# A fused graph-attention and FFN kernel: turning the normalised tokens by transposing DMA in place of TensorE

### What does this kernel compute?

```python
# x: (128, 64, 384) f32, adj: (128, 64, 64) f32, 12 heads of 32
def gnn(z, adj):                       # first phase, with z = layernorm(x)
    q, k, v = z @ Wq + bq, z @ Wk + bk, z @ Wv + bv      # split into 12 heads
    s = q @ k.T / sqrt(32) + beta * adj
    s = where(adj > 0, s, -9e15)
    return softmax(s) @ v
x = x + gnn(layernorm(x), adj)
x = x + ffn_block(layernorm(x))        # second phase (routing, attention, mix), third phase (MLP)
```

### What was edited?

The f32 transposes of TensorE are gone. ScalarE and VectorE now split the normalised tokens into f16 halves in their natural order (`z_high`, `z_low`, four pieces of 128x384 each a step), and the SyncE queue turns each piece by a transposing DMA, SBUF to SBUF, two for each of four tiles, so eight of 96 KB a step. The turned halves have two buffers. The first projection of a step waits for all eight. The PSUM bank that the transposes used becomes a second bank for the weighted sums, so that the sums of a tile wait for the division of the tile two before.

```diff
-        zh = a.sb("zT_high", [P, KC, TOK], F16)
-        zl = a.sb("zT_low", [P, KC, TOK], F16)
+        znh = a.sb("z_high", [P, TILES, D], F16)
+        znl = a.sb("z_low", [P, TILES, D], F16)
+        zh = a.sb("zT_high", [P, 2, KC, TOK], F16)
+        zl = a.sb("zT_low", [P, 2, KC, TOK], F16)
-        zT_ps = a.ps("zT_ps", [P, TOK])
-        o_ps = a.ps("pv_ps", [P, 512])
+        o_ps = [a.ps(f"pv_ps{n}", [P, 512]) for n in range(2)]
+        ZT = 16 * 2 * TILES
...
 # SyncE
+            def turn(s):
+                reach(sp, proj_done, NP * (s.i - 1))
+                for t in range(TILES):
+                    c = slice(P * t, P * t + P)
+                    sp.wait_ge(zl_done, TILES * s.i + t + 1)
+                    sp.dma_start_transpose(out=zh[:, s.par, :, c], in_=znh[:, t, :]).then_inc(zT_in, 16)
+                    sp.dma_start_transpose(out=zl[:, s.par, :, c], in_=znl[:, t, :]).then_inc(zT_in, 16)
...
+                if ahead.b < STEPS:
+                    turn(ahead)
+            turn(Step(0, 0))
             all_steps(body, FIRST, LAST)
...
 # ScalarE
-            def zT_high(s, k):
-                act.wait_ge(zT_done, KC * s.i + k + 1)
-                s_.copy(zh[:, k, :], zT_ps[:]).then_inc(zTh_done, 1)
+            def z_high(s, t):
+                act.wait_ge(z_done, TILES * s.i + t + 1)
+                if t == 0:
+                    reach(act, zT_in, ZT * s.i)
+                s_.copy(znh[:, t, :], z[:, t, :]).then_inc(zh_done, 1)
...
                     normalise(ah, 2)
+                    z_high(ah, 0)
+                    z_high(ah, 1)
                 if proj:
                     proj_high(nx, 5)
...
                     normalise(ah, 3)
+                    z_high(ah, 2)
+                    z_high(ah, 3)
                 if proj:
                     proj_high(nx, 7)
...
 # VectorE
-            def zT_low(s, k):
-                dve.wait_ge(zTh_done, KC * s.i + k + 1)
-                v.tensor_tensor(zl[:, k, :], zT_ps[:], zh[:, k, :], ALU.subtract).then_inc(zTl_done, 1)
+            def z_low(s, t):
+                dve.wait_ge(zh_done, TILES * s.i + t + 1)
+                v.tensor_tensor(znl[:, t, :], z[:, t, :], znh[:, t, :], ALU.subtract).then_inc(zl_done, 1)
...
                     proj_low(nx, 6)
+                if norm:
+                    z_low(ah, 0)
+                    z_low(ah, 1)
                 if main:
                     divide(s, 1)
                 if proj:
                     proj_low(nx, 7)
+                if norm:
+                    z_low(ah, 2)
+                    z_low(ah, 3)
...
 # TensorE
-            def zT(s, k):
-                if k == 0:
-                    pe.wait_ge(z_done, TILES * (s.i + 1))
-                reach(pe, zTl_done, KC * s.i + k)
-                for t in range(TILES):
-                    last = nc.tensor.transpose(zT_ps[:, P * t:P * t + P], z[:, t, P * k:P * k + P], ident[:])
-                last.then_inc(zT_done, 1)
...
             def proj(s, n):
                 reach(pe, projl_done, NP * s.i + n - 1)
+                if n == 0:
+                    pe.wait_ge(zT_in, ZT * (s.i + 1))
...
             def pv(s, t):
...
-                reach(pe, o_done, TILES * s.i + t)
+                reach(pe, o_done, TILES * s.i + t - 1)
...
             def body(s):
...
-                if turn:
-                    zT(nx, 0)
                 if main:
                     scores(s, 0)
                 if tail:
                     pT(prev, 3)
-                if turn:
-                    zT(nx, 1)
-                if tail:
                     pv(prev, 2)
-                if turn:
-                    zT(nx, 2)
```

More of the change, by code:

```diff
@@ L170, in gnn_phase @@
         p_ps = a.ps("pT_ps", [P, 2 * 512])
-        o_ps = a.ps("pv_ps", [P, 512])
+        o_ps = [a.ps(f"pv_ps{n}", [P, 512]) for n in range(2)]
         s3 = s_ps[:, 512 - KC * P:512 + KC * P].rearrange("p (j c) -> p j c", j=NJ)
         p3 = p_ps[:, 0:NJ * P].rearrange("p (j c) -> p j c", j=NJ)
-        o3 = o_ps[:, 0:HEADS * VW].rearrange("p (h c) -> p h c", h=HEADS)
+        o3 = [o[:, 0:HEADS * VW].rearrange("p (h c) -> p h c", h=HEADS) for o in o_ps]
         sem = a.sem
@@ L188, in gnn_phase @@
         pool_chain, rstd_done, xres_done = sem("pool_chain"), sem("rstd_done"), sem("xres_done")
-        z_done, zT_done, zTh_done, zTl_done = sem("z_done"), sem("zT_done"), sem("zTh_done"), sem("zTl_done")
+        z_done, zh_done, zl_done, zT_in = sem("z_done"), sem("zh_done"), sem("zl_done"), sem("zT_in")
         proj_done, projh_done, projl_done = sem("proj_done"), sem("projh_done"), sem("projl_done")
@@ L337, in normalise @@
                     act.wait_ge(rstd_done, s.i + 1)
-                    reach(act, zT_done, KC * s.i)
+                    reach(act, zl_done, TILES * s.i)
                 s_.activation(z[:, t, :], xin[:, s.par, t, :], ACT.Identity, bias=nmr[:, t:t + 1],
                               scale=rstd[:, t:t + 1]).then_inc(z_done, 1)
-            def zT_high(s, k):
-                act.wait_ge(zT_done, KC * s.i + k + 1)
-                s_.copy(zh[:, k, :], zT_ps[:]).then_inc(zTh_done, 1)
+            def z_high(s, t):
[3 more added lines that the diff above has]
+                s_.copy(znh[:, t, :], z[:, t, :]).then_inc(zh_done, 1)
             def proj_high(s, n):
@@ L369, in body @@
                 main, proj, norm, tail = 0 <= s.b < STEPS, nx.b < STEPS, ah.b < STEPS, prev.b >= 0
-                turn = 0 < nx.b < STEPS
-                if turn:
-                    zT_high(nx, 0)
-                    zT_high(nx, 1)
                 if tail:
                     pT_high(prev, 3)
-                if turn:
-                    zT_high(nx, 2)
                 if main:
@@ L419, in _ @@
                 normalise(first, t)
-            zT_high(first, 0)
+            for t in range(TILES):
+                z_high(first, t)
             for n in range(NW):
-                if n + 1 < KC:
-                    zT_high(first, n + 1)
                 act.wait_ge(scales_done, 1)
@@ L486, in divide @@
                 dve.wait_ge(pv_done, TILES * s.i + t + 1)
-                v.reciprocal(rs[:, t % 2, :], o3[:, :, HD]).then_inc(rs_done, 1)
+                v.reciprocal(rs[:, t % 2, :], o3[t % 2][:, :, HD]).then_inc(rs_done, 1)
                 dve.wait_ge(rs_done, TILES * s.i + t + 1)
                 reach(dve, x1_done, TILES * s.i + t - 1)
-                v.tensor_tensor(on[:, t % 2, :].rearrange("p (h d) -> p h d", h=HEADS), o3[:, :, 0:HD],
+                v.tensor_tensor(on[:, t % 2, :].rearrange("p (h d) -> p h d", h=HEADS), o3[t % 2][:, :, 0:HD],
                                 rs[:, t % 2, :].unsqueeze(2).to_broadcast([P, HEADS, HD]),
@@ L497, in body @@
                 main, proj, norm, tail = 0 <= s.b < STEPS, nx.b < STEPS, ah.b < STEPS, prev.b >= 0
-                turn = 0 < nx.b < STEPS
-                if turn:
-                    zT_low(nx, 0)
                 if main:
                     mask_scores(s, 0)
-                if turn:
-                    zT_low(nx, 1)
-                    zT_low(nx, 2)
                 if tail:
@@ L555, in _ @@
             v.tensor_reduce(tops[:, 1, 0:2], bst[:], AX_X, ALU.max, apply_absolute_value=True).then_inc(tops_done, 1)
-            zT_low(first, 0)
+            for t in range(TILES):
+                z_low(first, t)
             link = Links(dve, chain).link
@@ L564, in _ @@
             v.tensor_scalar(cscale[:], brec[:], TOP, None, ALU.mult).then_inc(scales_done, 1)
-            zT_low(first, 1)
             dve.wait_ge(scales_done, 1)
@@ L576, in _ @@
             link(v.tensor_tensor(onesl, cvb, ones, ALU.subtract))
-            zT_low(first, 2)
             for n in range(NW):
@@ L616, in proj @@
                     for k in range(KC):
-                        if n == 0:
-                            pe.wait_ge(zTl_done, KC * s.i + k + 1)
-                        last = three(ps[:], wh[:, w, k, c], wl[:, w, k, c], zh[:, k, :], zl[:, k, :],
+                        last = three(ps[:], wh[:, w, k, c], wl[:, w, k, c], zh[:, s.par, k, :], zl[:, s.par, k, :],
                                      k == 0, k == KC - 1)
@@ L623, in proj @@
                     for k in range(KC):
-                        last = three(ps[:, 0:D], zh[:, k, c], zl[:, k, c], wh[:, 2, k, :], wl[:, 2, k, :],
+                        last = three(ps[:, 0:D], zh[:, s.par, k, c], zl[:, s.par, k, c], wh[:, 2, k, :], wl[:, 2, k, :],
                                      k == 0, k == KC - 1)
@@ L665, in pv @@
                         c, j = slice(NODES * (h % 2), NODES * (h % 2) + NODES), KC * (h % 4 // 2) + h // 4
-                        last = three(o3[r, h, :], pth[r, t % 2, j, c], ptl[r, t % 2, j, c],
+                        last = three(o3[t % 2][r, h, :], pth[r, t % 2, j, c], ptl[r, t % 2, j, c],
                                      vh[r, s.par, t, h, :], vl[r, s.par, t, h, :], True, True)
@@ L718, in body @@
                     proj(nx, 9)
```

(2 more changed lines are left out.)

### Where does the old version spend its time?

One profiled execution on the slowest core, in us unless ns is written; L12 is line 12 of the kernel. 1 busy time (PEld: TensorE's weight loads), 2 busy tenths in 40 slices (PEclk: granted clock), 3 DMA queues, 4 the chain that ended last, 5 costly groups with the idle time before them and its releaser, 6 DMA issues. The chain is left out here.

```text
span 1965.6 us, 51154 instructions
## 1 busy us (share of the span) xinstructions
PE 1807.3 (92%) x22162; PEld 1100.0 (56%) x22162; DVE 1220.6 (62%) x2535; ACT 772.5 (39%) x1242; POOL 409.5 (21%) x473
## 2 busy tenths in 40 slices
PE   5999999999847999999999938999999999999999
PEld 2666666666524666656666624555555555555554
DVE  5777777777657666676766537555555555555554
ACT  3454555545325454554545314222222222222221
POOL 3566656566421010101001000000000000000000
PEclk9999999999858999999999978999999999999999
DMA  3112121121040121211111050111111111111100
GB/s 105 56 46 73 46 73 59 59 68 34 35 139 17 34 66 34 64 36 43 56 34 50 18 168 33 39 59 53 56 57 56 50 48 48 48 48 48 49 17 33
DMA packets 88954, 105.77 MB, mean 54 GB/s; under 512 B 25651, under 2 KB 88246, under 8 KB 88758
## 3 DMA queue, kind: packets, MB, share of 16 engines
q1 hardware_dynamic: 88758, 102.87, 16.2%
HBM read 65.11 MB, written 37.75 MB: 52 GB/s over the span
## 5 line engine op out<-in xcount | busy, mean ns | idle before, releaser
L885 ACT ACTIVATE mlp_act<-mlp_u_ps,mlp_u_bias,mlp_u_scale 128x512 f32<-128x512 f32 x192 | 149.3, 777 | 519.0 <-PE mlp_u_ps L1074 519.0
L963 DVE TENSOR_SCALAR mlp_act_high<-mlp_act,mlp_act_scale 128x512 f16<-128x512 f32 x192 | 93.3, 486 | 357.5 <-ACT mlp_act L885 271.2
L1091 PE MATMUL mlp_y_ps<-mlp_w_high,mlp_act_high 128*128 128x384 f16 x768 | 250.4, 326 | 1.3 <-DVE mlp_w_low L955 1.3
L1093 PE MATMUL mlp_y_ps<-mlp_w_high,mlp_act_low 128*128 128x384 f16 x768 | 250.4, 326 | 0.0
L1092 PE MATMUL mlp_y_ps<-mlp_w_low,mlp_act_high 128*128 128x384 f16 x768 | 250.4, 326 | 0.0
L1073 PE MATMUL mlp_u_ps<-mlp_zT_low,mlp_w_high 128*128 128x512 f16 x576 | 219.3, 381 | 0.0
L1072 PE MATMUL mlp_u_ps<-mlp_zT_high,mlp_w_high 128*128 128x512 f16 x576 | 219.3, 381 | 0.0
L1074 PE MATMUL mlp_u_ps<-mlp_zT_high,mlp_w_low 128*128 128x512 f16 x576 | 219.1, 380 | 0.0
L965 DVE SCALAR_TENSOR_TENSOR mlp_act_low<-mlp_act,mlp_act_scale,mlp_act_high 128x512 f16<-128x512 f32 x192 | 144.3, 751 | 6.9
L840 POOL TENSOR_SCALAR mlp_minus_mean<-mlp_mean_var 128x4 f32<-128x4 f32 x16 | 3.7, 234 | 660.8 <-DVE mlp_mean_var L928 660.8
L278 POOL TENSOR_TENSOR gnn_scores<-gnn_scores,gnn_row_max 128x768 f32<-128x768 f32 x64 | 94.3, 1474 | 167.7 <-DVE gnn_row_max L477 167.7
(11 more groups left out here) (347 smaller groups left out, 4860.1 us busy)
## 6 DMA issues: line engine op xcount, KB each, us to landing
gnn_x_in<-in_x_dram SPq DMA_DIRECT2D x16, 768.0 KB, 4.6
x_dram<-gnn_x_out SPq DMA_DIRECT2D x16, 768.0 KB, 4.8
mix_x_in<-x_dram SPq DMA_DIRECT2D x16, 768.0 KB, 6.2
h_dram<-mix_h_out SPq DMA_DIRECT2D x16, 768.0 KB, 4.3
mlp_h_in<-h_dram SPq DMA_DIRECT2D x16, 768.0 KB, 4.5
mlp_x_in<-x_dram SPq DMA_DIRECT2D x16, 768.0 KB, 7.0
out_dram<-mlp_out SPq DMA_DIRECT2D x16, 768.0 KB, 8.2
mlp_w_staging<-in_L_ffn_W_dram SPq DMA_DIRECT2D x6, 768.0 KB, 8.6
```

The costliest lines, as they stand in the source:

```text
L885: s_.activation(act32[:, c % 2, :], u_ps[c % BANKS][:], ACT.Gelu, bias=ubias[:, c:c + 1], scale=us[:, 0:1]).then_inc(gelu_done, 1)
L1091: mm(y, ah[:, c % RING, tk], w2h[:, c, :], start=c == 0, stop=False)
L1093: last = mm(y, al[:, c % RING, tk], w2h[:, c, :], start=False, stop=c == FC - 1)
```

### How fast was the old version?

| what | value |
|---|---|
| median of three runs | 1967.73 us |
| the profiled execution's own time | 1967.39 us |
| its span in the profile | 1965.6 us |
| TensorE matmul (PE) busy in the span | 1807.3 us, 92% |
| VectorE (DVE) busy | 1220.6 us, 62% |
| ScalarE (ACT) busy | 772.5 us, 39% |
| GpSimd (POOL) busy | 409.5 us, 21% |
| PE busy in 200 to 300 us | 97.23 us of 100 |
| DVE busy in 200 to 300 us | 77.49 us of 100 |
| ACT busy in 200 to 300 us | 51.80 us of 100 |
| granted TensorE clock in 200 to 300 us | 1.00 |

### What happened to the run time?

The kernel now needs 5.9% more time.

The changed kernel took 2083.59 us (median of five runs, 2081.35 to 2083.9), the kernel before 1966.77 us in the same set of runs. The ratio is 1.0594, 95% interval [1.0581, 1.0607]: slower by 117 us. Its profiled span is 2079.8 us, against 1965.6 us.

What follows compares the result with a forecast made beforehand. TensorE was taken as the first phase's limit, with the new transfer path deciding: minus 2.0 plus 4, about +2 us a step, 16 steps, +30 us, giving 1997 us, range 1932 to 2150 us.

Steps and rivals of the forecast that it cites:

- What a transfer costs: SyncE queue: a 96 KB transposing transfer takes 1.3 us, estimated between 0.6 and 2.9 us from plain transfers.
- That the transfers come 4 us late in a step: Before a step's first projection: eight transfers one after another end near 307 us, 4 to 5 us late.
- That the clock stays: TensorE in the first phase: the forecast gave no term for a change of its clock.
- That 0.5 us a step covers the new pieces on VectorE and ScalarE: Four new pieces of about 0.5 us replace three of 0.69 and 0.59 us, before the last projections' evacuation; 0.5 us allowed.
- That 2.5 us a step are saved on TensorE: First phase: twelve transposes (1.6 us) and two waits (0.6 + 0.3 us) leave TensorE's path, about 38 us in all.
- What stands behind the transfers: SyncE queue: the forecast gave no term for loads issued behind the eight transfers.

### Why was the prediction wrong in size?

The main cause of the measured outcome, slower by 117 us, is the row of eight transposing transfers on the one queue: each holds it for about 1.25 us, some for over 2 us, so the turned tokens are late, TensorE waits 4.1 us for them in each step of the first phase and then works at half clock. With the same transfers made but not waited for (later steps then read the first step's tokens), the kernel took 2005.5 us in place of 2083.6, two thirds of the loss. With the same bytes in four transfers it took 2009.5 us, and with the eight in an order that lets four of them start earlier 2007.8 us.

The prediction's sum was, for a step, minus 2.5 us on TensorE, plus 0.5 us for the new pieces on VectorE and ScalarE, and plus 4 us for late transfers: plus 2 us, about 30 us in all. A step grew by 7.7 us. Of the 5.7 us that the sum lacked, 3.0 are TensorE's work at a slower clock, a term that it did not have and the largest that failed; 1.9 are waits for the new path, 6.4 us against 4.5; and 0.8 are small waits, 2.2 us for k and 5.8 us without a known cause in 400 us.

- **What a transfer costs: right, in part by luck.** The prediction took 1.3 us for a transfer, an estimate between bounds of 0.6 and 2.9 us from plain loads. The trace shows 1.25 us on the queue. The reason for the number is another than the bounds suggest: it is a price of each transfer, not of its bytes. A transfer of 192 KB held the queue 1.275 us, one of 96 KB 1.254 us. Of the Trainium skill, the page "Advanced Engine Details and Errata", section X-Bar Transpose (TRN2), says that transposing transfers are as fast as regular ones. For the movement of the data no run here tests that. For the queue it does not hold here: the plain load of 768 KB held it 0.53 us and landed in 5.1 us, where 768 KB in eight transposing transfers took over 10 us of it. The page "DMA: Bandwidth & Descriptors" of the Trainium skill, Rules for kernel authors, advises joining many small transfers into one large one, and puts the size under which overhead rules at 64 KB. The trace agrees with the advice, also at 96 KB: four transfers in place of eight gained 74 us.
- **That the transfers come 4 us late in a step: too small, and its own times gave more.** It had the last transfer end near 307 us and TensorE ready for it near 301.1 us, which is 6 us. The 4 us are the distance to the old start of the projection, 303.27 us, which has the saving in it already, and the saving was then taken off once more. By its own times the sum was about plus 4 us a step. In the runs TensorE waited 4.1 us a step for the transfers and, ahead of that, 2.3 us for the low half of v, 6.4 us together; with the low halves of the tokens cut to two columns it was 5.7 and 0.7 us.
- **That the clock stays: missed.** The sum had no term for it. After each wait for the transfers the granted clock was 0.50 until some 3 to 5 us into the work, so TensorE's busy time rose by 1.4 us a step where 1.6 us of transposes had left it: 3.0 us a step. Of these, 2.4 us are what the granted clock lacked while TensorE worked; the rest was not taken apart. Eighteen matmuls a step that did nothing but fill the wait made the kernel 24 us faster (one run).
- **That 0.5 us a step covers the new pieces on VectorE and ScalarE: about right for the time, wrong for the pieces.** The pieces were taken for 0.5 us each, and the median of VectorE's was 1.2 us. They took 0.55 us in the first two steps, where GpSimd was not at work; later they run beside GpSimd's subtraction. The Trainium skill's page "SBUF — State Buffer", section Who interferes with whom, says that a VectorE instruction with two SBUF inputs contends with a GpSimd instruction that reads SBUF. The trace agrees, with two pieces that took 2.85 us from 313.92 us on while GpSimd subtracted (313.62 to 315.09 us) and added (to 316.36 us). TensorE waited 2.3 us a step for the low half of v behind them, yet most of this lay in front of the wait for the transfers, which would have been longer without it: with the pieces cut to two columns the kernel took 2072.5 us, 11 us less, 0.7 us a step.
- **That 2.5 us a step are saved on TensorE: they left the step, and bought next to nothing in the runs.** The prediction took transposes and waits off a TensorE that was 97% busy and called the whole of it time on the path. In the kernel before, with nine of the twelve transposes a step left out, the time was 1968.5 us against 1967.3 us, ratio 1.0014 [1.0004, 1.0023]: the idle time grows (the wait for the low half of the turned tokens from 7.8 to 12.4 us in 13 steps) and the clock falls in four of the steps. In the changed kernel, with the wait for the transfers, the work of the low halves and the late load of x all taken away, a step was 31.6 us, against 31.5 us before the change: other idle time had come up, 10.3 us of it in 383 us without a known cause. Why the saved time turns into waits there stays open.
- **What stands behind the transfers: missed.** The load of x is issued on the same queue behind the row. When the wait for the transfers and the work of the low halves were both taken away, the kernel still took 1999.8 us, and VectorE waited 28.1 us in ten steps for that load. With the load issued ahead of the row it took 1962.5 us, ratio 0.9974 [0.9963, 0.9985] to the kernel before. In the changed kernel itself VectorE did not wait for this load in 100 to 500 us, since the wait for the transfers came first.

The step's 7.7 us are 6.3 us more idle time (4.1 for the transfers, 2.3 for v and 0.8 of small waits, less the 0.9 us that was idle before) and 1.4 us more busy time (3.0 for the slower work, less 1.6 for the transposes). Fifteen steps make 115 us, and the first projection began at 25.0 in place of 22.4 us. What stays open: how the second bank for the weighted sums did by itself was not tried; in the kernel before, the wait that it takes away was 3.5 us in 11 steps.

### What carries over to other kernels?

Count transposing transfers by number, not by bytes, where they are of the size that was run here (96 and 192 KB): each held its queue for about the same time. So join them, issue first the ones whose data is there first, and put loads that others need ahead of them. Work taken from a busy engine pays only if nothing else ends at the same place: leave it out of the kernel before, without its replacement, and time that, ahead of building the replacement. A wait of some microseconds on TensorE was paid for twice here, as idle time and as slow work after it. And measure how late a new path is against the moment at which its reader would now be ready, or the saving is counted twice.

### What did the runs show of the hardware that I had not expected?

- A transposing transfer from SBUF to SBUF held the SyncE queue 1.25 us for 128x384 and 1.275 us for 128x768 two-byte elements (medians), and landed 2.4 us after its issue began where it was 96 KB; at times it held the queue 2 to 2.7 us.
- A VectorE instruction with both inputs in SBUF took 544 ns at best, 1225 in the median and 1585 at most, in steps where GpSimd was at work as well; one of two columns took 147, 434 and 1186 ns. At most, both took 1040 ns longer than at best, whatever the size, so this much is waiting and not work.
- With nine of twelve transposes a step left out of the kernel before, the granted clock fell to 0.50 in a step in which TensorE was idle for only 0.9 us, after a run of small products. In the kernel before, with all twelve 128x128 transposes there, it was 1.00 in every 1-us stretch from 100 to 500 us.
